# Four of eight expert up-projections weighted ahead of the matmul by GpSimd, with relu and square by ScalarE; tanh of u one slot earlier, half of dt one slot earlier

**Trace summary.** One profiled execution on the slowest core, in us unless ns is written; L12 is line 12 of the kernel. 1 busy time (PEld: TensorE's weight loads), 2 busy tenths in 40 slices (PEclk: granted clock), 3 DMA queues, 4 the chain that ended last, 5 costly groups with the idle time before them and its releaser, 6 DMA issues. The chain is left out here.

```text
span 870.9 us, 8715 instructions
## 1 busy us (share of the span) xinstructions
PE 722.3 (83%) x2360; PEld 318.8 (37%) x2360; DVE 697.2 (80%) x1286; ACT 498.8 (57%) x958; POOL 442.4 (51%) x406
## 2 busy tenths in 40 slices
PE   1864789888899988998999888997899789867957
PEld 1321334244334443343434443443335343322322
DVE  1443697799789997899789997899789978999852
ACT  1338365646576557656676648655766657543412
POOL 0000254764567454755476456745566547766500
PEclk9977788689899979998899989999999999976969
DMA  4303400330034103430054003420243004202103
GB/s 151 110 1 91 114 0 19 95 94 1 0 135 142 39 1 111 125 82 0 16 176 125 0 1 135 133 49 1 99 120 86 0 16 130 61 0 59 40 13 110
DMA packets 32977, 58.41 MB, mean 67 GB/s; under 512 B 6080, under 2 KB 15520, under 8 KB 32928
## 3 DMA queue, kind: packets, MB, share of 16 engines
q1 hardware_dynamic: 31776, 56.15, 21.9%
q10 hardware_dynamic: 1152, 1.70, 0.6%
HBM read 38.70 MB, written 2.36 MB: 47 GB/s over the span
## 5 line engine op out<-in xcount | busy, mean ns | idle before, releaser
L1364 POOL TENSOR_TENSOR pS<-hS,Crep 128x512 f32<-128x512 f32 x256 | 332.9, 1301 | 286.2 <-DVE hS L1042 285.6
L1042 DVE TENSOR_TENSOR_SCAN hS<-aS,pU 128x512 f32<-128x512 f32 x256 | 309.6, 1210 | 0.0
L473 PE MATMUL pU<-stk,rep_sel 128*128 128x512 f32 x256 | 169.4, 662 | 51.5 <-DVE hS L1042 47.3
L721 ACT ACTIVATE aS<-pA,a_neg 128x512 f32<-128x512 f32 x256 | 173.7, 678 | 64.0 <-PE pA L464 62.1
L1034 DVE TENSOR_TENSOR pU<-pU,Brep 128x512 f32<-128x512 f32 x256 | 176.2, 688 | 14.8 <-PE pU L473 14.5
L464 PE MATMUL pA<-stk,rep_sel 128*128 128x512 f32 x256 | 115.5, 451 | 29.1 <-ACT aS L721 28.7
L473 PEld LDWEIGHTS pU<-stk,rep_sel 128*128 128x128 f32 x256 | 53.8, 210 | 156.0 <-DVE hS L1042 95.7
L481 PE MATMUL pY<-pS,sum_sel 128*32 128x512 f32 x512 | 82.1, 719 | 0.0
L464 PEld LDWEIGHTS pA<-stk,rep_sel 128*128 128x128 f32 x256 | 54.5, 213 | 70.0 <-ACT aS L721 40.7
L434 PE MATMUL bank_x<-xnT_x,w1T 128*128 128x512 f32 x126 | 68.8, 629 | 10.0 <-ACT Crep L1009 10.0
L783 ACT ACTIVATE hid<-tS 128x512 f32<-128x512 f32 x56 | 35.4, 632 | 69.3 <-DVE tS L1154 61.7
(11 more groups left out here) (244 smaller groups left out, 1008.0 us busy)
## 6 DMA issues: line engine op xcount, KB each, us to landing
wbc<-w_dram SPq DMA_DIRECT2D x64, 512.0 KB, 4.9
stk<-lo SPq DMA_DIRECT2D x64, 128.0 KB, 2.7
stk<-hi_dt SPq DMA_DIRECT2D x32, 128.0 KB, 2.5
stk<-hi_du SPq DMA_DIRECT2D x32, 128.0 KB, 2.4
x_in<-in_x SPq DMA_DIRECT2D x8, 256.0 KB, 6.8
out<-x SPq DMA_DIRECT2D x7, 256.0 KB, 2.6
w1T<-in_w1T ACTq DMA_DIRECT2D x2, 256.0 KB, 3.8
w2T<-in_w2T ACTq DMA_DIRECT2D x2, 256.0 KB, 13.3
```

Source lines behind the costliest of these rows:

```text
L473: pe.matmul(pU[g % 3][:], rep_sel[:, s, :], stk[1][h][:, q, :], start=True, stop=True).then_inc(durep_ok, 1)
L721: act.activation(aS[k % 4][:], pA[:], ACT.Exp, scale=a_neg[:, k:k + 1]).then_inc(dA_ok, 1)
L1042: dve.tensor_tensor_scan(hS[k % 4][:], aS[k % 4][:], pU[g % 3][:], 0.0, ALU.mult, ALU.add).then_inc(h_ok, 1)
L1364: pool.tensor_tensor(pS[k % 8][:], hS[k % 4][:], Crep[p][:], ALU.mult).then_inc(p_ok, 1)
```

**Timings so far.**

| | before |
|---|---|
| median of 3 runs | 875.86 us (872.10 to 878.84) |
| the profiled execution, time | 872.77 us |
| its span | 870.9 us |
| mean granted TensorE clock | 0.902 |
| PE busy | 722.3 us (83%) |
| VectorE (DVE) busy | 697.2 us (80%) |
| ScalarE (ACT) busy | 498.8 us (57%) |
| GpSimd (POOL) busy | 442.4 us (51%) |

**Task.**

```python
def ffn(x):                                    # 8 experts, 2 chosen for each token, and a shared one
    logits = einsum('btd,ed->bte', x, gate_w)
    idx = top_k(logits + lb_bias, 2)
    w = sigmoid(logits[idx]); w = w / (sum(w) + 1e-6)
    we = w scattered to 8 experts, 0 where not chosen
    hidden = square(relu(einsum('nd,ehd->neh', x, w1)))
    moe = einsum('ned,ne->nd', einsum('neh,edh->ned', hidden, w2), we)
    return moe + square(relu(x @ cfc.T)) @ cproj.T

def ssm(x):
    xz = rmsnorm(x, norm_w) @ in_proj_w.T; u, z = split(xz)
    u = silu(causal_conv4(u))
    dt_low, B, C = split(u @ x_proj_w.T)
    dt = softplus(dt_low @ dt_proj_w.T + dt_proj_b)
    h_t = exp(dt_t * A) * h_(t-1) + dt_t * u_t * B_t;  y_t = sum_n(h_t * C_t)
    return rmsnorm((y + u * D) * silu(z) @ out_proj_w.T + x, norm_f_w)

x = x + 0.5 * ffn(layernorm(x))
x = x + ssm(layernorm(x))
x = x + 0.5 * ffn(layernorm(x))
```

**Modification.** Of the eight gated experts of x, those with even position j (1 to 8) in the sequences after the first take another way. GpSimd multiplies the tokens by the square root of the gate weight before the up-projection (`weigh`, into `tS[0]`, in slots 0, 2, 4 and 6), TensorE projects the weighted tokens, and ScalarE does relu out of PSUM and then the square. VectorE has no part in these. The weight is not negative, so relu of the weighted product is the weighted relu. The odd positions stay as they were. In addition the tanh of u, with its table load, goes from slot 17 to 16, and the second half of the dt projection from slot 24 to 23.

```diff
--- before.py
+++ after.py
@@ -181,6 +181,7 @@
         xnT_ok = {c: sem(f"xnT_{c}") for c in C}
         biased_ok = {c: sem(f"biased_{c}") for c in C}
         ex_ok = {c: sem(f"ex_{c}") for c in C}
+        xw_ok = sem("xw"); rx_ok = sem("rx")
         we_ok = sem("we")
         lwe_ok = sem("lwe")
         sq_ok = sem("sq")
@@ -216,6 +217,14 @@
 
             return n < NB - 1
 
+        def t_count(m, j):
+
+            return E + (m - 1) * (E // 2) + (j + 1) // 2
+
+        def front_count(m, j):
+
+            return (m - 1) * (E // 2) + j // 2
+
         def use_w(m, u):
             return m * UW + u
 
@@ -237,8 +246,8 @@
 
         Y_LN, Y_NORM, Y_XM, Y_T, Y_RES = 10, 11, 12, 13, 14
         Y_TAP = ((14, 14, 14, 14), (15, 15, 16, 16))
-        Y_Z, Y_TANH, Y_SILU, Y_XP = (15, 17), (17, 18), (18, NT - 1), 19
-        Y_DT, Y_EX, Y_LG, Y_TM, Y_HI = (20, 24), (20, 25), (21, 27), (22, 28), (23, 29)
+        Y_Z, Y_TANH, Y_SILU, Y_XP = (15, 17), (16, 18), (18, NT - 1), 19
+        Y_DT, Y_EX, Y_LG, Y_TM, Y_HI = (20, 23), (20, 25), (21, 27), (22, 28), (23, 29)
         Y_DT2, Y_DTU, Y_SPLIT, Y_LO = (22, 28), (23, 29), (24, 30), (24, 30)
         Y_B, Y_C = 22, 27
 
@@ -429,9 +438,13 @@
                     pe.wait_ge(C_ok, m)
                 elif j == 1:
                     pe.wait_ge(relu_ok["x"], m + 1)
+                elif j % 2 == 0:
+                    pe.wait_ge(t_ok["x"], t_count(m, j - 1))
+                    pe.wait_ge(xw_ok, front_count(m, j))
                 else:
-                    pe.wait_ge(t_ok["x"], m * E + j - 1)
-                pe.matmul(bank["x"][:], w1T[:, first_order[j], :], xnT["x"][p][:], start=True, stop=True).then_inc(full["x"], 1)
+                    pe.wait_ge(rx_ok, front_count(m, j - 1))
+                tokens = tS[0] if j > 0 and j % 2 == 0 else xnT["x"][p]
+                pe.matmul(bank["x"][:], w1T[:, first_order[j], :], tokens[:], start=True, stop=True).then_inc(full["x"], 1)
 
             def ordered_down(m, j):
                 pe.wait_ge(hid_ok["x"], m * (E + 1) + j + 1)
@@ -493,7 +506,7 @@
                             ordered_down(m, j)
                     if k == X_T:
                         pe.wait_ge(oT_ok["x"], m + 1)
-                        untranspose("x", (t_ok["x"], m * E + E), oT)
+                        untranspose("x", (rx_ok, front_count(m, E)), oT)
                 if "w" in parts:
                     if k == W_OUT:
                         for h in range(HV):
@@ -776,10 +789,15 @@
                     act.wait_ge(relu_ok["x"], m + 1)
                     act.activation(xz[:, 1, :], xz[:, 0, :], ACT.Square).then_inc(hid_ok["x"], 1)
                     return
-                else:
-                    act.wait_ge(t_ok["x"], m * E + j)
                 if j >= 2:
                     act.wait_ge(hid_used["x"], m * (E + 1) + j - 1)
+                if j % 2 == 0:
+                    act.wait_ge(full["x"], use_x(m, UX_MM + j) + 1)
+                    act.activation(hid[0][:], bank["x"][:], ACT.Relu).then_inc(rx_ok, 1)
+                    act.wait_ge(rx_ok, front_count(m, j))
+                    act.activation(hid[0][:], hid[0][:], ACT.Square).then_inc(hid_ok["x"], 1)
+                    return
+                act.wait_ge(t_ok["x"], t_count(m, j))
                 act.activation(hid[j % 2][:], tS[j % 2][:], ACT.Square).then_inc(hid_ok["x"], 1)
 
             def softplus_exp(h, m):
@@ -1146,8 +1164,7 @@
 
             def ordered_relu(m, j):
                 e = j - 1
-                if e % 2 == 0:
-                    dve.wait_ge(w_bcast["x"][e // 2], m * 16 + 16)
+                dve.wait_ge(w_bcast["x"][e // 2], m * 16 + 16)
                 dve.wait_ge(full["x"], use_x(m, UX_MM + j) + 1)
                 if j >= 2:
                     dve.wait_ge(hid_ok["x"], m * (E + 1) + j - 1)
@@ -1177,7 +1194,7 @@
                     dve.wait_ge(full["w"], use_w(q, U_FIN) + 1)
                     dve.scalar_tensor_tensor(flat(x2), bank["w"][:], 0.5, flat(x2), ALU.mult, ALU.add).then_inc(out_ok, 1)
                 if "x" in parts:
-                    for j in range(1, E + 1):
+                    for j in range(1, E + 1, 2):
                         if k == X_U[j]:
                             ordered_relu(m, j)
                     if k == X_FIN:
@@ -1363,6 +1380,18 @@
                     pool.wait_ge(ysum_ok, n * (NT // CG) + k // CG - 1)
                 pool.tensor_tensor(pS[k % 8][:], hS[k % 4][:], Crep[p][:], ALU.mult).then_inc(p_ok, 1)
 
+            def weigh(m, j, p):
+                e = j - 1
+                pool.wait_ge(w_bcast["x"][e // 2], m * 16 + 16)
+                pool.wait_ge(xnT_ok["x"], m + 1)
+                if j == 2 and m <= 2:
+                    pool.wait_ge(hid_ok["x"], m * (E + 1))
+                elif j == 2:
+                    pool.wait_ge(hid_ok["w"], (m - 2) * (E + 1))
+                else:
+                    pool.wait_ge(full["x"], use_x(m, UX_MM + j - 2) + 1)
+                pool.tensor_tensor(tS[0][:], xnT["x"][p][:], wbc[:, e, :], ALU.mult).then_inc(xw_ok, 1)
+
             def y_gate(n, p):
                 pool.wait_ge(yd_ok, n * HV + 1)
                 pool.wait_ge(silu_z_ok, n + 1)
@@ -1416,6 +1445,8 @@
 
             def iteration(n, p, parts):
                 for k in range(NT):
+                    if "x" in parts and k < E - 1 and k % 2 == 0:
+                        weigh(n + 1, k + 2, 1 - p)
                     c_product(n, k, p)
                     if k == Y0_SLOT:
                         y_gate(n, p)
```

**Forecast.** VectorE was taken to bound the slots touched. Evictions 12 us plus tanh 10 us made 22 us, less about 4 us for clock and contention: 18 us off 875.9, so 858 us, 8 times in 10 between 845 and 873 us.

**After the run.** Change in run time: -1.1%.

The changed kernel takes 866.37 us (median of 4 runs, 864.73 to 867.27). The kernel before takes 876.91 us (4 runs, 872.10 to 878.84). The ratio is 0.9888, 95% interval 0.9846 to 0.9931: faster by 1.1%. The profiled execution after took 867.27 us (span 865.5 us), 5.5 us less than the one before; that one was among the fastest of its kernel, so the traces differ by less than the medians.

What follows compares the result with a forecast made beforehand.

Steps and rivals of the forecast that it cites:

- 22 us of gains: Sum of the forecast's gains: 12 us from evictions taken off VectorE, 10 us from the earlier tanh, nothing from dt's shift.
- I take two thirds, 12 us: Front slots: 28 VectorE evictions of 0.67 us removed, 18.8 us, of which 12 us come back as PE has little slack.
- a window from slot 3 on with 21.28 of 25: Front-slot stretch of 25 us: VectorE busy 23.98, PE 21.28, so PE has only 3.7 us of slack.
- The late weighing that the forecast feared: Part of the slower case: up-projections wait for late weighings by as much again as scans and products stretch, 0.8 us each.
- The mechanism named as the danger: GpSimd's products slow VectorE operations beside the 28 weighings: 45 us lost, about 890 us; chance of slower by over 1%: 0.08.
- about 4 us for TensorE's clock and for contention: Deduction from the 22 us of gains, leaving 18 us off 875.9 us.
- The tanh: Slot 18: tanh of u ends 2.4 us earlier, cutting VectorE's 3.47 us wait; 17 us in seven iterations, 10 us kept.
- the exps queued behind it: ScalarE's exps behind the earlier tanh, with the later z half, give some back: 10 of 17 us kept.
- I count as nothing: The shift of dt's second half to an earlier slot was given no gain.
- ScalarE has the room: ScalarE takes 28 relus of about 0.65 us, some 2.6 us more in an iteration, and can absorb them.

**Why the time fell by 1.1% and not by 2.1%.**

**The outcome.** 10.5 us were gained, 18 forecast; 866.4 us lies in the forecast range of 845 to 873 us. The gain comes from the shifts of the tanh and of dt: with them alone the kernel takes 864.6 us, ratio 0.9874. In slot 18 VectorE waits 1.04 us for the tanh in place of 3.47 us, and the slot falls from 6.41 to 4.17 us. The experts moved from VectorE to GpSimd and ScalarE bring none of it: alone they make 879.1 us, ratio 1.0035, slightly slower. That the time still lies in the range is owed to the shifts and to the width of the range: 12 of the 22 us of gains that the forecast added up were to come from the experts, and none of them did. (A slot is one of the 32 steps of an iteration; a weighing is the GpSimd product of the tokens by a gate weight; the product by C is GpSimd's other product, one in each slot.)

**The step that failed: "I take two thirds, 12 us".** The forecast took 28 evictions of 0.67 us off VectorE, 18.8 us, and let 12 of them reach the end. In fact the move cost 3 us by itself. Two things showed why.

- In slots 0 to 2 VectorE was nearly full before (8.67 of 9.1 us in the window over them), but TensorE was right behind it, busy for all 9.1 us, where the forecast had looked at a window from slot 3 on with 21.28 of 25. With the second eviction gone the third comes no sooner, 5.61 us after the first in place of 5.69, and VectorE idles 0.92 us. Making three pairs of down-projection matmuls narrow cut that wait only to 0.60 us, and handing the one PSUM bank of the up-projections over earlier too cut it to 0.28, but a product of two SBUF tiles then ran into GpSimd's product by C and took 1.11 us in place of 0.69. The slots stayed between 9.1 and 9.4 us in all these runs from iteration 2 on; the same narrow matmuls in the kernel before changed nothing (9.38 us). There the removed eviction was worth nothing.
- In slot 3 the removed eviction saved its 0.6 us, and more was lost. Without it VectorE's small layer statistics start while GpSimd's product by C still runs, and the first of them, a subtraction into gap_x, takes 0.58 us in place of 0.17. The third weighing starts right behind that product, and the addition into var_x, 128x4, takes 1.24 us in place of 0.16. Slot 3 goes from 3.90 to 4.80 us. Holding this one weighing back until the statistics were done brought slot 3 to 3.72 us and the kernel to 857.0 us, ratio 0.9787. This is the main cause of the missing time that a run has shown: 6.5 of the 8.2 us between the two profiled executions are slot 3. Another 2.1 us are slots 4 to 8 of two iterations, where TensorE's granted clock was 0.50 in the whole change and 1.00 with the weighing held back; whether the wait brought that is not shown. With it the moved experts bring 7.6 us beyond the shifts, still under the 12 of the forecast.

Slots 4 to 8 did give something: 14.24 to 13.55 us in the run with the weighed experts alone. The late weighing that the forecast feared showed once: in iteration 1 TensorE waited 1.19 us for the first weighing, and slots 0 to 2 took 10.43 us in place of 9.26.

**The mechanism named as the danger was the right one, with another victim.** The forecast feared that GpSimd slows VectorE's large operations beside it by 0.8 us each, to 890 us. The 256 scans take 1,210 ns before and 1,208 ns after: one of their inputs is in PSUM, and they are not touched. What suffers are operations with both inputs in SBUF. They wait for the rest of GpSimd's operation whatever their own length, so in proportion the smallest suffer most: var_x, 0.16 us long, lost 1.08 us, and the silu product of u, 1.23 us long, lost 0.17 us. The page "SBUF — State Buffer" of the Trainium skill, section "Who interferes with whom", states both halves: a VectorE instruction with at most one SBUF input, outside the two-port modes, does not contend, and one with two SBUF inputs contends with a GpSimd instruction that reads SBUF. By both, the traces here agree: 1,208 ns for the scans beside the added GpSimd products, 1.24 us for the addition into var_x. In the forecast this stood as "about 4 us for TensorE's clock and for contention"; slot 3 alone cost 6.5 us by the run that held the weighing back, a term of its own that the forecast did not have.

**The tanh: right in mechanism and nearly in size.** Forecast was an end 2.4 us earlier, 17 us in seven iterations, with 10 us kept. VectorE's wait fell from 24.2 to 7.3 us, 16.9 us. Alone the shift brought 7.7 us (ratio 0.9912). The give-back was as named, "the exps queued behind it", about 1.1 of the 2.24 us that slot 18 gains: ScalarE reads the projection 5.57 us after the tanh in place of 4.45. One part was not foreseen: the silu product, at its new time, meets GpSimd and takes 1.40 us in place of 1.23.

**dt's second half: "I count as nothing".** With the tanh and dt's second half both shifted the ratio is 0.9874, with the tanh alone 0.9912. The intervals overlap, so 3 us are likely and not certain.

**ScalarE has the room: right.** Its busy time rose from 498.8 to 515.2 us. The slots with weighed experts from 4 to 8 did not lengthen with it in the run with the weighed experts alone.

**What to carry to other kernels.**

Before an operation is moved from VectorE to GpSimd, list VectorE's operations with two SBUF inputs in the same slots, the tiny ones too: each can wait for a whole GpSimd operation, and two GpSimd operations back to back leave nearly no gap. A wait that lets the small ones go first can be worth more than the move; here the kernel with it was 9 us faster, of which 6.5 us are the slot it was meant for. And read the slack of the other engines in the very slots from which work is taken: where TensorE is busy throughout as well, time taken off VectorE can come back as a wait. The busy share alone does not say which of the two holds the slot: here narrower matmuls changed nothing in the kernel before, and 0.22 us after the eviction was gone.

**What the runs showed of the hardware.**

- A VectorE addition of 128x4 numbers took 1.24 us beside a GpSimd product of 1.28 us that had started 0.07 us before it, and 0.15 us once the product stood behind it. It ended with the product.
- GpSimd is held up in its turn. In the kernel after, a GpSimd subtraction of 1.28 us started at 367.19 us; the silu product of [128 x 1024], both inputs in SBUF, started 0.31 us later and took 2.05 us, where one of the same shape took 1.23 us in the kernel before; GpSimd's product by C, right behind the subtraction, took 2.26 us in place of 1.30 us:

```profile
367.50 2.05 DVE L1239 SCALAR_TENSOR_TENSOR uz<-uz,xz 128x1024 f32<-128x1024 f32 x1
...
368.43 2.26 POOL L1381 TENSOR_TENSOR pS<-hS,Crep 128x512 f32<-128x512 f32 x1
```

- The 256 scans of 128x512, with one input in PSUM and one in SBUF, took 1.20 to 1.22 us each, in the kernel before and with the 28 added GpSimd products.
- In the kernel after, TensorE's pair of matmuls for one weighed up-projection took 2.08 us from 198.30 us on, at a granted clock of 0.50 (1.2 GHz), and 1.12 us one iteration later, from 292.83 us on, at 1.00 (2.4 GHz).
- The table load of ScalarE takes 1.28 us, and the tanh starts 0.01 to 0.02 us after it, in every place shown here.
